# One edge-aggregation kernel: chunk 0 shares a buffer and a product stage with chunk 1, and the ring has 14 slots

**Profile.** One profiled execution on the slowest core, in us unless ns is written; L12 is line 12 of the kernel. 1 busy time (PEld: TensorE's weight loads), 2 busy tenths in 40 slices (PEclk: granted clock), 3 DMA queues, 4 the chain that ended last, 5 costly groups with the idle time before them and its releaser, 6 DMA issues.

```text
span 1474.2 us, 27742 instructions
## 1 busy us (share of the span) xinstructions
PE 1162.4 (79%) x8452; PEld 822.6 (56%) x8452; DVE 986.1 (67%) x2866; ACT 653.6 (44%) x1416; POOL 852.4 (58%) x856
## 2 busy tenths in 40 slices
PE   5754057787778888988988998989999899966538
PEld 3543024465556666656666666656666676645514
DVE  7997477667665656557665877758887677744047
ACT  6664463233223333244443545356775567610025
POOL 4787756656566666666666666655555656630026
PEclk9786555589999999999999999999999999987859
DMA  6335622255555555555656555555555656579732
GB/s 209 130 153 212 227 85 50 68 157 163 146 171 172 167 155 177 166 172 157 174 148 183 167 163 154 169 161 159 154 158 164 181 156 174 158 184 295 237 112 80
DMA packets 98193, 238.40 MB, mean 162 GB/s; under 512 B 22596, under 2 KB 36243, under 8 KB 95845
## 3 DMA queue, kind: packets, MB, share of 16 engines
q1 hardware_dynamic: 74558, 183.96, 39.8%
q0 software_dynamic: 23488, 52.66, 14.2%
HBM read 203.19 MB, written 33.36 MB: 160 GB/s over the span
## 4 chain that ended last, share of the span: by engine, by line
PE 58%; DVE 12%; issue 10%; DMA 8%; POOL 5%; another core or an unknown queue 3%; DVEq 3%; ACT 1%; SPq 0%; POOLq 0%; ACTq 0%
PE ps L1319 25%; PE ps L1304 15%; PE ps L1282 11%; DMA q<-product_parts 3%; PE ps L1285 3%; DVE big L1022 3%; DMA product_parts<-big 2%; PE ps L1323 2%; POOL big L588 2%; DVE q L1030 2%; DVE big L1010 1%; DVEq L983 1%; DVE mask L998 1%; DVE big L955 1%
## 5 line engine op out<-in xcount | busy, mean ns | idle before, releaser
L600 POOL DMA_INDIRECT q<-node_table,src_g x734 | 706.6, 963 | 459.6 <-PE ps L1285 203.2
L1319 PE MATMUL ps<-big,q 128*128 128x298 bf16 (+2 forms) x4116 | 570.3, 281 | 47.2 <-DMA q<-product_parts 34.9
L1319 PEld LDWEIGHTS ps<-big,q 128*128 128x128 bf16 x4116 | 365.8, 102 | 139.2 <-DMA q<-product_parts 38.3
L1022 DVE TENSOR_TENSOR big<-big,ps 128x490 f32 (+1 forms) x434 | 276.4, 637 | 209.0 <-PE ps L1304 135.0
L735 ACT ACTIVATE hot_b<-off_b,ones 128x512 bf16<-128x512 bf16 x231 | 166.5, 721 | 513.1 <-PE ps L1304 346.3
L1282 PE MATMUL ps<-mask,q 128*128 128x96 f32 x1468 | 250.8, 297 | 99.9 <-DVE mask L998 63.9
L1030 DVE TENSOR_SCALAR q<-iota_a,q 128x490 bf16<-128x490 f16 (+1 forms) x922 | 294.2, 363 | 46.9 <-issue 17.7
L1304 PE MATMUL ps<-q,hot_b 128*128 128x490 bf16 (+1 forms) x922 | 266.2, 383 | 58.8 <-issue 30.5
L730 ACT ACTIVATE off_b<-iota_b,q 128x128 bf16<-128x128 bf16 x922 | 294.0, 389 | 6.3
L1282 PEld LDWEIGHTS ps<-mask,q 128*128 128x128 f32 x1468 | 215.5, 208 | 144.1 <-DVE mask L998 79.0
L1010 DVE TENSOR_TENSOR big<-big,ps 128x120 f32 x367 | 101.5, 276 | 114.4 <-PE ps L1285 55.9
(11 more groups left out here) (130 smaller groups left out, 665.6 us busy)
## 6 DMA issues: line engine op xcount, KB each, us to landing
q<-product_parts SPq DMA_DIRECT2D x343, 388.0 KB
product_parts<-big SPq DMA_DIRECT2D x12, 1552.0 KB, 5.8
q<-node_table,src_g POOLq DMA_INDIRECT x734
node_table<-big SPq DMA_DIRECT2D x12, 280.0 KB, 3.0
own_part<-big SPq DMA_DIRECT2D x12, 256.0 KB, 3.1
big<-own_part SPq DMA_DIRECT2D x3, 1024.0 KB, 9.2
dense_columns<-q SPq DMA_DIRECT2D x5, 596.0 KB
big<-dense_columns SPq DMA_DIRECT2D x5, 596.0 KB, 5.7
```

Of the source, the lines that this page charges most:

```text
L600: pool.indirect_dma_start(out=ring[:, t % R, :], out_offset=None, in_=table, in_offset=bass.IndirectOffsetOnAxis(ap=src_g[:, t:t + 1], axi ...
L1022: nc.vector.tensor_tensor(to, to, ps[:, 1 + cg % 2, 0:NT * w].rearrange("p (a w) -> p a w", w=w), ALU.add).then_inc(counts_added, 1)
L1319: last = nc.tensor.matmul(ps[:, 3 + m, 0:n], c[:, LEAD + P * (MIX * part + m):LEAD + P * (MIX * part + m + 1)], counts[k % 2][:, a, 0:n], ...
```

**Timings so far.**

| | before |
|---|---|
| median time | 1469.85 us |
| profiled execution: own time, span | 1476.02 us, 1474.2 us |
| mean granted clock of TensorE | 0.884 |
| TensorE products, busy | 1162.4 us (79%) |
| VectorE, ScalarE, GpSimd busy | 986.1, 653.6, 852.4 us |
| chain that ended last, by engine | PE 58%, DVE 12%, issue 10%, DMA 8% |
| chain, by line | L1319 25%, L1304 15%, L1282 11% |

**Reference program.**

```python
H = gelu(X @ W1.T + b1)
X_src = H[src]
W_tar = gelu(X_src @ WA.T) @ WB.T                    # 4 weights per edge
cross = X_src[:, :, None] * W_tar[:, None, :]
agg = gelu(segment_sum(cross, dst, num_nodes))
out_edge = einsum('ehm,em->eh', agg[dst], W_tar)
cnt = segment_sum(ones, dst, num_nodes)
agg_node = segment_sum(out_edge, dst, num_nodes) / maximum(cnt, 1)
out = gelu(concat([agg_node, H], axis=1)) @ W2.T + b2
```

**Change tried.** Chunk 1 is 300 columns wide now and chunk 0 stays at 100. Both lie side by side in the second table of counts (odd chunks use its columns from 100 on, chunk 0 its columns 0 to 100), whose pitch becomes 400. Chunk 0's counting groups are woven into stages 1 to 5 (`LOW_GROUPS`), beside the chunk that each of them counts; the last stage counts nothing, and multiplies 400 columns at once. There are six product stages in place of seven. The sums of the last stage lie in four banks of 100 columns instead of two. The gathers are spread anew (`GATHERS`), and in the last stage end six slots early. To make room the ring shrinks from 18 slots to 14, `off_b` is gone, so that ScalarE writes the first pass of a one-hot batch straight into `hot_b`, and `dloc_g` is bf16, compared with a bf16 iota. The reduction for the largest count is cut into seven pieces.

```diff
-EDGE = [0, 100, 398, 696, 994, 1292, 1590, 1792]
+EDGE = [0, 100, 400, 698, 996, 1294, 1592, 1792]
-BW = max(WIDE) + CW
+S = K - 1
+LOWEST = EDGE[2]
+PITCH = [max(WIDE[2::2]), LOWEST]
-R = 18
+R = 14
-GATHERS = [30, 55, 55, 55, 55, 54, 52, 11]
+GATHERS = [30, 47, 59, 59, 59, 58, 55]
+LOW_GROUPS = [0, 14, 10, 6, 3, 1, 0]
...
+def weave(a, b):
+    at = [((i + 0.5) / len(part), n, x) for n, part in enumerate((a, b)) for i, x in enumerate(part)]
+    return [x for _, _, x in sorted(at)]
...
+        mine = [(k, j) for j in range(GROUPS[k])] if k >= 1 else []
+        mine = weave(mine, [(0, j) for j in range(low, low + LOW_GROUPS[stage])])
...
+def half(k):
+    return k % 2 if k else 1
+def first_column(k):
+    return EDGE[1] if k % 2 else 0
+def moving(k):
+    return (0, LOWEST) if k == 1 else (first_column(k), first_column(k) + WIDE[k])
+def sum_columns(k):
+    n = moving(k)[1] - moving(k)[0]
+    banks = MIX if k == 1 else 2
+    return [(m, n // banks * m, n // banks * (m + 1)) for m in range(banks)]
...
-        dloc_g = sb("dloc_g", [P, TG])
+        dloc_g = sb("dloc_g", [P, TG], bf16)
-        off_b = sb("off_b", [P, HB, P], bf16)
...
             def hot_batch(b):
                 n = min(HB, CTT - HB * b)
-                if b >= 1:
-                    act.wait_ge(hot_b_ready, b)
+                if b >= 2:
+                    act.wait_ge(counted, HB * (b - 1))
                 for i in range(n):
-                    t = HB * b + i
-                    last = nc.scalar.activation(off_b[:, i, :], iota_b[:, :], ACT.Abs, bias=nkey_b[:, t:t + 1])
+                    t = KEYS[HB * b + i]
+                    last = nc.scalar.activation(hot_b[:, b % 2, i, :], iota_b[:, :], ACT.Abs, bias=nkey_b[:, t:t + 1])
                 last.then_inc(off_ready, 1)
                 act.wait_ge(off_ready, b + 1)
-                if b >= 2:
-                    act.wait_ge(counted, HB * (b - 1))
-                nc.scalar.activation(hot_b[:, b % 2, 0:n, :], off_b[:, 0:n, :], ACT.Relu,
+                nc.scalar.activation(hot_b[:, b % 2, 0:n, :], hot_b[:, b % 2, 0:n, :], ACT.Relu,
                                      bias=ones[:, :], scale=-1.0).then_inc(hot_b_ready, 1)
...
-                nc.vector.tensor_tensor(eq[:, g % MB, :, :], iota[:, None, :].to_broadcast([P, G, W]),
+                nc.vector.tensor_tensor(eq[:, g % MB, :, :], iota_b[:, None, 0:W].to_broadcast([P, G, W]),
...
                     for m in range(MIX):
                         if a == 0 and s >= 2:
                             pe.wait_ge(evacuated, EV * (s - 2) + EV_BANK[m])
                         for part in range(SPL):
                             last = nc.tensor.matmul(ps[:, 3 + m, 0:n], c[:, LEAD + P * (MIX * part + m):LEAD + P * (MIX * part + m + 1)],
-                                                    counts[k % 2][:, a, 0:n], start=(a == 0 and part == 0),
+                                                    counts[k % 2][:, a, c0:c1], start=(a == 0 and part == 0),
                                                     stop=(a == NT - 1 and part == SPL - 1))
-                            if m < 2 and part == 0:
-                                nc.tensor.matmul(ps[:, 3 + m, n:n + n // 2], c[:, 0:P],
-                                                 counts[k % 2][:, a, n // 2 * m:n // 2 * (m + 1)],
-                                                 start=False, stop=False)
+                            if m in sums and part == 0:
+                                d0, d1 = sums[m]
+                                nc.tensor.matmul(ps[:, 3 + m, n:n + d1 - d0], c[:, 0:P],
+                                                 counts[k % 2][:, a, c0 + d0:c0 + d1], start=False, stop=False)
```

More of the change, by code:

```diff
@@ L58 @@
 EV = MIX + 2
+EV_LAST = 2 * MIX
 EV_BANK = [2, 4, 5, 6]
@@ L70 @@
 PRE = 30
-GATHERS = [30, 55, 55, 55, 55, 54, 52, 11]
-assert sum(GATHERS) == NG and len(GATHERS) == K + 1 and DT * P == D0
+GATHERS = [30, 47, 59, 59, 59, 58, 55]
+LOW_GROUPS = [0, 14, 10, 6, 3, 1, 0]
+assert sum(GATHERS) == NG and len(GATHERS) == S + 1 and DT * P == D0
+assert sum(LOW_GROUPS) == GROUPS[0] and len(LOW_GROUPS) == S + 1
 GPS = 7
@@ L80, with __init__ @@
 MS = 3
+class Count:
+    def __init__(self, chunk, index, number, first):
+        self.chunk = chunk
+        self.index = index
+        self.number = number
+        self.first = first
+        self.size = GSZ[chunk]
+        self.key = TILE0[chunk] + GSZ[chunk] * index
 class Slot:
@@ L93, in share @@
     return range(n * q // slots, n * (q + 1) // slots) if 0 <= q < slots else range(0)
+def weave(a, b):
+    at = [((i + 0.5) / len(part), n, x) for n, part in enumerate((a, b)) for i, x in enumerate(part)]
+    return [x for _, _, x in sorted(at)]
 def schedule():
-    out, g0 = [], 0
-    for stage in range(K + 1):
+    out, g0, low, tile, number = [], 0, 0, 0, 0
+    for stage in range(S + 1):
         slots = NT if stage else PRE
         k = K - 1 - stage
+        mine = [(k, j) for j in range(GROUPS[k])] if k >= 1 else []
+        mine = weave(mine, [(0, j) for j in range(low, low + LOW_GROUPS[stage])])
+        low += LOW_GROUPS[stage]
+        counts = []
+        for c, j in mine:
+            counts.append(Count(c, j, number, tile))
+            number += 1
+            tile += GSZ[c]
         first, last = (2, NT - 3) if stage else (0, PRE)
+        until = NT - 6 if stage == S else slots
         for q in range(slots):
-            gathers = [g0 + g for g in share(GATHERS[stage], q, slots)]
-            counts = [(k, j) for j in share(GROUPS[k], q - first, last - first)] if k >= 0 else []
-            out.append(Slot(stage, q, q if stage else None, gathers, counts))
+            out.append(Slot(stage, q, q if stage else None,
+                            [g0 + g for g in share(GATHERS[stage], q, until)],
+                            [counts[i] for i in share(len(counts), q - first, last - first)]))
         g0 += GATHERS[stage]
@@ L110 @@
 SLOTS = schedule()
+KEYS = [c.key + t for slot in SLOTS for c in slot.counts for t in range(c.size)]
+BUILT = [sum(len(slot.counts) for slot in SLOTS if slot.stage < s) for s in range(S + 1)]
+def half(k):
[8 more added lines that the diff above has]
+    return [(m, n // banks * m, n // banks * (m + 1)) for m in range(banks)]
 def gnn_kernel(nc, x, src_e, dst_e, dst_g, w1t, b1, wat, wbt, w2t, b2, out):
@@ L142, in gnn_kernel @@
         most_d = dram("largest_counts", [P])
-        HALF = NT * BW // 2
-        big = sb("big", [P, 2 * HALF + PL * NA])
-        ACC0 = 2 * HALF
+        HALF = NT * PITCH[0] // 2
+        ACC0 = HALF + NT * PITCH[1] // 2
+        big = sb("big", [P, ACC0 + PL * NA])
         def at(first, size):
             return big[:, first:first + size]
-        counts = [at(b * HALF, HALF).bitcast(bf16).rearrange("p (a n) -> p a n", n=BW) for b in (0, 1)]
+        counts = [at(b * HALF, NT * PITCH[b] // 2).bitcast(bf16).rearrange("p (a n) -> p a n", n=PITCH[b]) for b in (0, 1)]
         acc = at(ACC0, PL * NA).rearrange("p (m n) -> p m n", m=PL)
-        dn = at(HALF, MIX * D0).rearrange("p (m n) -> p m n", m=MIX)
-        QW = 3104 + R * ROW + 2 * CTT + HA * NT * CW // 2 + MIX * max(WIDE)
+        dn = at(0, MIX * D0).rearrange("p (m n) -> p m n", m=MIX)
+        assert MIX * D0 <= HALF and NT * D <= ACC0 - HALF
+        QW = 3104 + R * ROW + 2 * CTT + HA * NT * CW // 2 + MIX * SW
         q = sb("q", [P, QW])
@@ L166, in gnn_kernel @@
         STAGE0 = HOT0 + HA * NT * CW // 2
-        stage = q[:, STAGE0:STAGE0 + MIX * max(WIDE)].rearrange("p (m n) -> p m n", m=MIX)
-        sstage = sb("sstage", [NP, max(WIDE)])
+        stage = q[:, STAGE0:STAGE0 + MIX * SW].rearrange("p (m n) -> p m n", m=MIX)
+        sstage = sb("sstage", [NP, LOWEST])
         src_g = sb("src_g", [P, TG], i32)
-        dloc_g = sb("dloc_g", [P, TG])
+        dloc_g = sb("dloc_g", [P, TG], bf16)
         base_g = sb("base_g", [1, NG], i16)
@@ L247, in gnn_kernel @@
         frow = [q[0:1, STAGE0 + CGG * i:STAGE0 + CGG * (i + 1)] for i in range(2)]
-        assert 2 * CGG <= MIX * max(WIDE) and NG <= CGG and CWS[K - 2:] == [CWS[K - 1]] * 2
+        assert 2 * CGG <= MIX * SW and NG <= CGG and CWS[K - 2:] == [CWS[K - 1]] * 2
         acc_g = at(0, PL * NACC).rearrange("p (m n) -> p m n", m=PL)
@@ L418, in count_wait @@
         def count_wait(k):
+            if k == 0:
+                return NAB
             r = (K - 1 - k) // 2
@@ L463, in _ @@
             sp.wait_ge(keys_ready, 1)
-            for u in range(K * NT):
+            for u in range(S * NT):
                 s, a = 1 + u // NT, u % NT
@@ L476, in _ @@
                     sp.dma_start(sums_d[:, EDGE[k]:EDGE[k + 1]], sstage[:, 0:WIDE[k]]).then_inc(dense_stored, 16)
-                if s == K and a == 6:
+                if s == S and a == 18:
                     sp.wait_ge(counted, CTT)
@@ L481, in _ @@
                     sp.dma_start(tmax_r, bounds[1:2, :]).then_inc(rows_loaded, 16)
[L482 to L485, removed]
```

(97 more changed lines are left out.)

49 lines of the change are left out of this document (25 added, 24 removed).

**After the run.** The kernel now needs 0.75% more time.

| | before | changed |
|---|---|---|
| median time, 13 runs each on the same chip | 1476.09 us | 1486.5 us |
| ratio to the kernel before | 1 | 1.0075, interval 1.005 to 1.01 |
| profiled execution: own time, span | 1476.02, 1474.2 us | 1477.78, 1475.8 us |
| TensorE busy, mean granted clock | 1162.4 us, 0.884 | 1151.7 us, 0.897 |

A whole stage is gone, and the kernel is 0.75% slower; 0.969 was forecast. Windows are single executions and not corrected for the chip, which can make 7 us of a stretch of 700 (estimated from these medians). The changed kernel's profiled execution is also 9 us under its median: its span is 1.6 us longer than that of the kernel before, not 10.

A forecast was written before the change was run, and what follows sets the result against it. TensorE was taken to set the pace in the middle of the kernel, VectorE and ScalarE having slack. The terms -88.6 + 23 + 8 + 8 + 5 = -45 us gave 1424 us, between 1402 and 1446.

The forecast's parts named there:

- The seventh stage and its reload of the weight tiles: Chunk 0's own product stage at the end, with its second load of 49 weight tiles: removed whole, 88.6 us off.
- The 204 counting tiles of chunk 0: Counting at 0.27 us per tile moves from the sixth stage into stages 1 to 5, equally full: neutral.
- A gathered group: Eleven groups of gathered edges leave the seventh stage for full ones, 0.6 to 0.9 us of TensorE each: 8 us added.
- Five microseconds for waits by the in-place batch: ScalarE's one-hot tiles lose their separate buffer, so first passes start only when an earlier batch is used up: 5 us added.
- The last stage: Now the sixth: 102 more columns on 588 products add about 23 us, 98 further sum products 8 us.
- The price per column: TensorE products: 154 ns for 298 columns and 77 ns for 100, so 0.39 ns per column.
- a sum product: Last stage: 98 further sum products on TensorE at some 77 ns each, 8 us added.
- The shorter ring: Fewer ring slots add nothing, since transfers run several slots ahead.
- The bf16 comparison: It relieves VectorE, which does not set the pace: no gain in time.
- The strongest way to be slower: First passes of 1.56 us exposed ahead of 65 of 230 batches: 100 us back, 1525 us; slower given chance 0.05.

**Why the prediction was wrong.**

The main cause of the measured outcome: the removed stage took 88.6 us off, and the stages that remain grew by 90.6 us where the prediction reckoned 44. The largest part that one edit shows is the buffer of the one-hot tiles. In the changed kernel ScalarE writes its first passes straight into the buffer that TensorE reads. With a separate buffer put back, it took 1437.2 us against 1460.7 for the kernel before on the same chip, a ratio of 0.984 instead of 1.0075: 35 us, where 5 were reckoned. The same edit put alone into the kernel before made it 1.1% slower (1476.7 against 1460.7 us).

The rest, the 20 us between 0.984 and the forecast 0.969, goes with the groups of gathered edges as far as the runs show. The change's denser spread of them over the middle stages (59 groups where there were 55), put alone into the kernel before, made it 2.4% slower (1511.8 against 1475.7 us). But no run took this part back: with the buffer back and 55 groups in the middle stages again, the last stage had to carry 71 and the ratio stayed at 0.984. That the groups are the whole of the rest is argued from their prices and not shown.

Point by point:

- *The seventh stage and its reload of the weight tiles go whole, 88.6 us.* Right. TensorE's 34.9 us of waits for the reload went with it.
- *The 204 counting tiles of chunk 0, 55 us, move neutrally out of the sixth stage into earlier ones.* Right in neither half. Where they came in they cost less: with the separate buffer and 55 groups per stage the middle stages took 698.0 us against 686.7, for 121 more tiles, 0.1 us each, and TensorE's idle time there fell from 65.9 to 56.8 us. Where they left, the last stage grew no shorter (see below).
- *A gathered group costs its TensorE time, 0.6 to 0.9 us; moving eleven costs 8 us.* This is the first step that failed. The group was priced as work of one engine, and nineteen moved, not eleven. The change's spread put alone into the kernel before cost 3.4 us per added group in the middle stages and gave back 1.0 us per group where they were taken away. The eleven groups, and eight more from stage 1, went to the middle stages (16) and the last one (3).
- *Five microseconds for waits by the in-place batch.* The second step that failed; the mechanism was named, but it cost 35 us. The reading was that ScalarE had slack, 315 us busy of 683. Slack on average says nothing of a chain: free the buffer, four first passes of 1.28 us together, a second pass of 0.72 us, then TensorE. ScalarE waited for TensorE in the kernel before as well (513.1 us ahead of the second passes); the change put the first passes behind that wait, so that 2.0 us of work instead of 0.7 stand between a freed buffer and the next products.
- *The last stage: by the terms of the sum the sixth stage's 170.4 us, less 55 for the tiles, plus 31 for the columns, so 146.* The third step that failed: it took 181.4 us, 177.0 with the separate buffer. The step took TensorE's products to set the pace there. TensorE's work did not fall either: it was busy 160.3 us in the sixth stage before and is busy 160.3 us now, at a granted clock of 0.92 instead of 1.00. The price per column came from products at two granted clocks, 0.99 and 0.77, and a sum product was put at 77 ns, where its line shows over 200 (sixth stage before, last stage now):

```profile
L1323 PE MATMUL ps<-big,q 128*128 128x149 bf16 x98 | 22.3, 228 | 0.0
L1387 PE MATMUL ps<-big,q 128*128 128x100 bf16 x196 | 42.1, 215 | 1.3 <-issue 1.3
```

Yet the columns are not what the stage waits for. With 100 of the 400 columns left out of 47 units it still took 174.4 us, TensorE idling 11 us more at a lower clock. It follows the gathers: 149.4 us with 20 groups less, 223.7 with 16 more, 1.4 to 2.9 us per group. With the checks of bounds and of the largest count left out, 29.5 us of VectorE, the stage was 6.5 us shorter, on a chip 1% faster.
- *The shorter ring costs nothing.* Right for the kernel before, where it alone gave 1.0013 (0.9994 to 1.0031); in the changed kernel not tried.
- *The bf16 comparison gives nothing.* Right, and for a simpler reason: it is no faster, 202 ns against 200.
- *The strongest way to be slower* was the exposed first passes, with 100 us. It was the right mechanism, and 35 us of it came.

Still open is why four more groups in a stage of 49 slots cost 14 us when no engine is full. The kernel before with that spread alone shows where the 55.0 us are: 24.8 us more idle on TensorE and 30.2 us more busy. Its granted clock fell from 0.99 to 0.96, and products that are the same in number took longer (stages 2 to 5, before and with the spread):

```profile
L1319 PE MATMUL ps<-big,q 128*128 128x298 bf16 x2352 | 363.3, 293 | 9.1 <-issue 8.1 <-ACT sstage L743 0.8
L1319 PE MATMUL ps<-big,q 128*128 128x298 bf16 x2352 | 377.3, 298 | 23.0 <-issue 15.8 <-ACT sstage L743 5.0 <-ACT q L741 1.7
```

The Trainium skill (TensorE: Matmul & The Clock Gate, Part 1) has throttling as the default state that activity releases, and this trace agrees: the clock is lower in the stages that idled more. What starts the idle spells was not isolated: most have no releaser in the profile. Nine or ten of the 49 slots of such a stage now hold two groups, in place of five or six; a spread with the groups in other slots was not tried.

**What to carry to other kernels.**

Do not price a moved piece of work by its time on the busiest engine when it passes through several: here a gathered group goes through GpSimd, VectorE, TensorE and VectorE again, was put at 0.6 to 0.9 us of TensorE, and cost 1.0 to 4.7 us by the stage and the kernel, and the cheapest test is to move it alone in the kernel before. Count the memory that a change frees to make room as part of the change: one buffer of 1 KB per partition was worth 35 us, more than a third of the stage that it helped to remove. And when a removed wait leaves no gain, cut the trace at the same event in both kernels and compare stage by stage before looking at any line.

**What the runs showed of the hardware.**

- The comparison of 48 elements took 200 ns with an f32 operand and 202 ns with all operands in bf16 (kernel before, then changed kernel):

```profile
L989 DVE TENSOR_TENSOR eq<-iota,dloc_g 128x48 bf16<-128x48 f32 x367 | 73.3, 200 | 24.3 <-PE ps L1285 17.9
L1042 DVE TENSOR_TENSOR eq<-iota_b,dloc_g 128x48 bf16<-128x48 bf16 x367 | 74.2, 202 | 42.8 <-remote 18.5 <-PE ps L1346 13.4 <-issue 3.9
```

- Less TensorE work in a stage can lower its clock: with a quarter of the last stage's columns left out its idle time went from 17.9 to 29.0 us and the mean granted clock from 0.94 to 0.88, between its levels of 1.2 and 2.4 GHz, one execution each. That gave back part of the gain: busy time fell by 13.7 us where 22 were reckoned.
